# A wait for the landing of the previous group's gathers at the head of each group of a graph-convolution kernel

### What does this kernel compute?

```python
def gcn_conv(x, W, b, src, dst, n_nodes):
    ...
    norm = dinv[s] * dinv[d]
    xw = x @ W
    msg = xw[s] * norm[:, None]
    out = jax.ops.segment_sum(msg, d, num_segments=n_nodes)
    return out + b
...
x = x + gnn(layernorm(x), edge_index, ...)      # two gcn_conv, batch norm, relu
x = x + moe(layernorm(x), ...)                  # router, top 2, three-layer experts
```

### What was edited?

At the head of each group but the first, GpSimd also waits until the second four gathers of the group just issued have landed. `landed_before` counts the uses of that ring place within a loop step; the value is 64 for each use. For group 0 of the first convolution the value is 0 and no wait is made.

```diff
                         if c % CPG == 0:
                             g = i * (STAGE_BUFS * STAGE // CPG) + c // CPG
                             wait(pool, groups_used, g - RING + 1 + layer * NG)
+                            landed_before = (c // CPG - 1) // RING + 1
+                            wait(pool, got[(c // CPG - 1) % RING * 2 + 1],
+                                 16 * QUAD * (i * (STAGE_BUFS * STAGE // SLOTS) + landed_before + layer * (NG // RING)))
                             hold(pool)
                         pool.indirect_dma_start(
```

### Where does the old version spend its time?

The page is one execution under the profiler, slowest core; times in us unless marked ns, Lnnn a source line. Parts: engine busy times, 40 slices in busy tenths (PEclk is TensorE's granted clock), DMA queues, the critical chain, the costliest instruction groups (busy, mean ns, idle before and its releaser), DMA issues.

```text
span 6087.3 us, 54331 instructions
## 1 busy us (share of the span) xinstructions
PE 3342.8 (55%) x14189; PEld 2561.8 (42%) x14190; DVE 1651.6 (27%) x3727; ACT 919.7 (15%) x2020; POOL 3537.9 (58%) x3625
## 2 busy tenths in 40 slices
PE   4545554354545455544444454454555445659998
PEld 4433333233433333333333333333333333548887
DVE  8311111111111111141111111111111114657777
ACT  5100000000000000030000000000000002545556
POOL 0467666666766666726676666676676663331111
PEclk5677777676777667777777776777777767779999
DMA  3633333333333333353333333333333333341111
GB/s 111 195 94 94 93 93 93 94 93 92 95 96 93 93 92 94 94 171 92 94 95 93 94 92 93 94 93 94 97 95 93 91 93 81 90 128 50 49 49 42
DMA packets 264811, 573.75 MB, mean 94 GB/s; under 512 B 67247, under 2 KB 141970, under 8 KB 264466
## 3 DMA queue, kind: packets, MB, share of 16 engines
q0 software_dynamic: 170496, 464.56, 26.2%
q1 hardware_dynamic: 93074, 105.92, 5.9%
q10 hardware_dynamic: 1152, 2.20, 0.1%
HBM read 514.17 MB, written 58.26 MB: 94 GB/s over the span
## 4 chain that ended last, share of the span: by engine, by line
POOL 30%; another core or an unknown queue 22%; issue 21%; PE 19%; DVE 3%; ACT 2%; DMA 2%; DVEq 1%; SPq 0%; POOLq 0%; ACTq 0%
POOL spare L692 30%; PE ps L2013 7%; PE ps L1805 5%; PE ps L2028 3%; PE ps L1705 1%; PE ps L1931 1%; PE ps L1733 1%; DVE spare L1213 1%; DVEq L1226 1%; PE ps L1827 1%; DMA spare<-messages,idx_stage 1%; DMA rows_mem<-in_x_dram 1%; ACT acc L873 1%; ACT spare L905 0%
## 5 line engine op out<-in xcount | busy, mean ns | idle before, releaser
L692 POOL DMA_INDIRECT spare<-messages,idx_stage x3328 | 3308.9, 994 | 1656.0 <-issue 1166.6
L1805 PE MATMUL ps<-spare 128*128 128x256 f32 x6656 | 2055.5, 466 | 1693.9 <-issue 644.3
L1805 PEld LDWEIGHTS ps<-spare 128*128 128x128 f32 x6656 | 1529.4, 237 | 2178.3 <-issue 1162.3
L1213 DVE TENSOR_TENSOR spare<-iota_bf,tables 128x1024 f32<-128x1024 bf16 x420 | 508.6, 1223 | 1435.8 <-remote 1056.6
L1230 DVE TENSOR_TENSOR acc<-acc,ps 128x256 f32 x416 | 175.6, 422 | 2637.8 <-remote 1852.6
L824 ACT ACTIVATE win_rows<-ps 128x512 f32<-128x512 f32 x208 | 124.2, 597 | 4637.2 <-remote 3494.8
L1705 PE MATMUL ps<-ident,win_rows 128*128 128x128 f32 x832 | 159.3, 325 | 594.1 <-ACT win_rows L824 363.7
L2013 PE MATMUL ps<-acc 128*128 128x256 f32 (+1 forms) x2048 | 416.7, 355 | 4.2 <-issue 3.2
L750 POOL DMA_INDIRECT out_dram<-acc x112 | 113.0, 1009 | 524.9 <-DVE acc L1655 393.0
L1705 PEld LDWEIGHTS ps<-ident,win_rows 128*128 128x128 f32 x832 | 121.3, 169 | 643.4 <-issue 630.1
L2013 PEld LDWEIGHTS ps<-acc 128*128 128x128 f32 x2048 | 351.2, 191 | 47.6 <-issue 5.7
(11 more groups left out here) (287 smaller groups left out, 2011.7 us busy)
## 6 DMA issues: line engine op xcount, KB each, us to landing
spare<-messages,idx_stage POOLq DMA_INDIRECT x3328
rows_mem<-in_x_dram SPq DMA_DIRECT2D x54, 448.0 KB, 3.9
acc<-routed_rows SPq DMA_DIRECT2D x48, 268.0 KB, 2.9
spare<-dinv_row SPq DMA_DIRECT2D x56, 224.0 KB, 4.2
messages<-spare SPq DMA_DIRECT2D x23, 448.0 KB, 5.7
spare<-in_x_dram SPq DMA_DIRECT2D x22, 448.0 KB, 4.3
messages<-ring SPq DMA_DIRECT2D x19, 448.0 KB, 4.0
messages<-rows_mem SPq DMA_DIRECT2D x14, 448.0 KB, 4.0
```

Source lines behind the costliest of these rows:

```text
L692: pool.indirect_dma_start(out=slots[:, c % SLOTS, :], out_offset=None, in_=t_dram[layer], in_offset=bass.IndirectOffsetOnAxis(ap=idx_stage ...
L1213: dve.tensor_tensor(onehot[:, u, :, :], iota_bf[:, 0:WIN].unsqueeze(1).to_broadcast(shape), relT[:, bass.ds(g * CPG, CPG)].unsqueeze(2).to ...
L1805: last = pe.matmul(ps[0:WIN, q // 2, u * D:(u + 1) * D], onehot[:, u, j, 0:WIN], slots[:, q * CPG + j, :], start=j == 0, stop=j == CPG - 1)
```

### How fast was the old version?

| what | value |
|---|---|
| time, median of 3 runs | 5516.95 us (5504.29 to 5518.88) |
| span of the profiled execution | 6087.3 us |
| GpSimd (POOL) busy | 3537.9 us, 58% of the span |
| TensorE matmul (PE) busy | 3342.8 us, 55% |
| VectorE (DVE) busy | 1651.6 us, 27% |
| ScalarE (ACT) busy | 919.7 us, 15% |
| DMA moved | 573.75 MB, mean 94 GB/s |
| chain that ended last | POOL 30%, unknown queue 22%, issue 21%, PE 19% |

### Faster or slower?

The changed kernel takes 6503.27 us, the median of 4 runs (6501.16 to 6504.51), against 5510.62 us of the kernel before, the median of 4 runs (5499.77 to 5518.88). The ratio is 1.18, 95% interval 1.1786 to 1.1815: 993 us more. The profiled execution took 6501.16 us, with a span of 6499.4 us.

What follows compares the result with a forecast made beforehand. GpSimd's issue of gathers was taken to bound both aggregations. To 5517 us the prediction added 818 us (1.97 us for each of 415 heads) and took off 90 us given back: 6245 us, range 5950 to 6420 us.

Steps and rivals of the forecast that it cites:

- GpSimd is the pace-setter: Both aggregations: GpSimd's gather issue sets the pace, 10.0 us a group, 4160 us for 416 groups of the 5516.95 us measured.
- the landing takes 1.86 us from the end of the issue: Group heads: 1.86 us from issue end to landing, read from TensorE's starts, where 0.30 us passed before; adds 1.56 us.
- The step that failed: Group heads: GpSimd's gap before the next gather priced at 1.86 us in place of 0.30, adding 1.56 us a head.
- the head gather starts cold: First gather behind each head wait: 1.36 us in place of 0.95, adding 0.41 us for each of 415 heads.
- 90 us are given back: Heads where GpSimd had already stopped for a full ring: the wait is free there, so 90 us come off.
- the net cost (818 - 90): All 415 heads: 1.97 us each, 818 us together, less 90 us for waits that are free at existing stops.
- The strongest way to the other side: TensorE's holes come from gathers in unbroken flight; draining closes them for less than it costs, near 5400 us; chance faster 0.06.

### Why was the prediction too low?

Forecast were 6245 us, with a range of 5950 to 6420; measured were 6503, outside the range. The direction was right, and the mechanism in the main: the cost of one term was mis-sized. The main cause of the result is this: GpSimd's issue of gathers sets the pace of both aggregations, and at 414 group heads it now stands still until its own newest gather has landed, with a gap of 2.57 us (mean) in place of 0.30. That is 940 us of the 993. With the wait asked for the first half of the preceding group, same instructions, the kernel took 5528.77 us against 5530.11 before; with the wait moved behind two gathers, 5525.17. Only the landing that nothing covers costs time.

Point by point:

- That GpSimd is the pace-setter: right. With the wait asked for the first half of the preceding group, the profiled execution (span 5508.8 us) has no stop in an aggregation. GpSimd's gaps in the changed kernel are 991 us longer than there, and the change cost 993 us of time. The pace of 1.25 us a gather holds for most; the mean there is 1.29 us, as some gathers take up to 2 us.
- That the landing takes 1.86 us from the end of the issue: right, if taken as what it was read from, TensorE's start. In the changed kernel TensorE began 1.83 us (median) after the last issue's end. The trace has 2.7 us (median) from a gather's start to its landing, 1.79 us from its end. The Trainium skill, "DMA: Bandwidth & Descriptors", in the section on the anatomy of one DMA on the GpSimd path, gives about 2.0 us fixed plus the bytes at 436 GB/s, and lays most of the fixed part to the confirmation that the last byte has landed. For the 128 KB of one gather that is an estimate of 2.3 us; the trace has 2.7, and the measurement decides.
- The step that failed: the 1.86 us to TensorE's start were taken as the time to GpSimd's next issue too, so that GpSimd's own delay behind the landing was put at nothing. The head gap was priced at 1.86 us; it is 2.57. From the same landing GpSimd starts 0.73 us later than TensorE (median). The 0.71 us that the price lacked, times 415 heads, are 295 us too few. What these 0.7 us are made of was not tried; with the wait moved behind two gathers they were seen to run from the landing, also where GpSimd was still issuing. The profile before had the sign of it. One stop of GpSimd for `groups_used`, 6.75 us long, ended with a gather at 294.49 us; ScalarE and VectorE, which in the kernel wait for the same count of this semaphore (the profile names no releaser), had begun 0.7 us earlier:

```profile
293.79 0.60 ACT L824 ACTIVATE win_rows<-ps 128x512 f32<-128x512 f32 x1 [53.52 <-remote]
293.80 1.23 DVE L1213 TENSOR_TENSOR spare<-iota_bf,tables 128x1024 f32<-128x1024 bf16 x1 [25.68 <-remote]
```

- That the head gather starts cold, at 1.36 us in place of 0.95: wrong. It takes 0.94 us. This term put 170 us too much into the sum and hid part of the error of the one above. It was read from a single stop; of 86 stops at heads in the profile before, 55 were followed by a gather of 0.94 or 0.95 us and 31 by one of 1.35 to 1.48. What tells them apart was not tried.
- That 90 us are given back where GpSimd had stopped anyway: wrong by the whole 90 us. None of the 414 waits was free; the shortest gap is 2.44 us. The stops in the profiled execution of before (489.4 us of idle time that was not issue, in a span of 6087.3 us) can't have been in the timed runs of 5511 us, if one goes by the kernel that waits for the first half of the preceding group: it takes the same time and has 9.8 us of such idle time. Where nothing stops, nothing is given back.
- Not foreseen: 37 gaps of 1.7 us, one to every 88 gathers, 52 us.

These four differences, 295 - 170 + 90 + 52 = 267 us, added to the 728 us that were forecast as the net cost (818 - 90), make 995 us; measured were 993. An agreement this close is in part luck, as the runs of the kernel before alone spread over 19 us.

The strongest way to the other side was that the drain would close holes of TensorE. It had nothing to close in a kernel without stops. TensorE's matmuls on the gathered rows took 564 ns, against 466 in the profile before and 514 with the wait asked for the first half of the preceding group; the granted clock over the span was 0.747, 0.743 and 0.794, so the clock doesn't order them, and what made them longer was not tried. TensorE spent 2383.9 us waiting for gathers, so this isn't on the path.

### What carries over to other kernels?

An engine that issues DMAs back to back and sets the pace must not wait for the newest of them: the price is the landing, plus the engine's own delay behind it, times the number of waits. If a landing must be known, wait for one that is older than landing and delay together (here 2.57 us), and the wait is free: with one gather of 1.25 us issued in between, the usual wait still cost 1.03 us, with two it cost nothing. For the price of a blocking wait read the gap of the engine that is to wait, not the start of another engine that waits for the same event. Before a stop in a profile is counted as slack, compare the span with the timed runs; and before a single row becomes a price, look at the other rows of its kind.

### What did the runs show of the hardware?

- GpSimd starts later than the others from the same event: 0.73 us after TensorE from a landing (median in the changed kernel), and 0.70 us after ScalarE at one stop for a count that TensorE's matmuls raise. The delay runs from the event, also while GpSimd is still issuing: with the wait behind two gathers, the next gather never began less than 0.78 us after the landing. The Trainium skill, "Perfetto Trace Analysis", in the section on the lifecycle of an instruction, says that the wait for a semaphore, its propagation and the data movement of a DMA lie outside the window that the profiler shows. The trace agrees: the gather's own record stays at 0.94 us at a head, and the whole price stands in the gap ahead of it.
- Every 88th gather has something extra of 1.4 us in the changed kernel, and of about 2.2 us with the wait before the second gather, and in both it follows the group's head. In the two kernels whose GpSimd isn't blocked (the wait for the first half of the preceding group, and the wait behind two gathers) no such gap shows; in the profile before, 9 gaps of 1.2 to 1.7 us stand at the same places. Whether something is covered there while gathers are being issued, or doesn't occur, the runs don't tell, nor what it is; 88 gathers are 11 groups, and the loop body has 64 gathers, so it isn't the loop's jump.
- A profiled execution can carry stops that the timed runs can't have had: 6087.3 us of span beside 5511 us, for the kernel before alone. The five other profiles lie within 3 us of their own execution's time.
